# First attention of a two-layer block: score products in 64x64 quadrants, value products on two column halves

### What is the reference?

```python
def _L0_xattn_ref(q, k, v, igate_w, igate_b, fgate_w, fgate_b, out_w):
    ...
    log_f = jax.nn.log_sigmoid(fg)
    cs = jnp.cumsum(log_f, axis=-1)
    diff = cs[..., :, None] - cs[..., None, :]
    ...
    D = jnp.exp(log_D - max_log_D)
    qk = jnp.einsum('bhsd,bhtd->bhst', qh, kh) / jnp.sqrt(jnp.float32(dh))
    C = qk * D
    normalizer = jnp.maximum(jnp.abs(C.sum(-1, keepdims=True)), jnp.exp(-max_log_D))
    h = jnp.einsum('bhst,bhtd->bhsd', C / (normalizer + EPS), vh)
    ...
x = x + jnp.tanh(g_xattn[0]) * _L0_xattn_ref(_layernorm(x, axis=-1), ctx_1024, ctx_1024, ...)
```

### What was edited?

The scores of a tile are four products of 64x64 weights with 256 columns each: row half r holds heads 4r to 4r+3, the batch is c, and the result goes to partition half r xor c of one half bank for each batch. Two tiles (four half banks) are held rather than four, and TensorE's order in turn n becomes scores of n+1, decay of n+2, values of n. The padded keys are gone, with their memsets and loads; the raw values have a buffer of their own, with the feature halves of odd batches crossed as the scores are, and are loaded by 12 transfers that wait for nothing. The value products have weights of 128x64 and 34 columns, one for each mask and batch, the two batches into the two partition halves. ScalarE evicts each tile with two instructions on 128 partitions rather than four on 64. The transposes of the gate sums are split likewise. Left out of the diff are the names of semaphores and two signals.

```diff
@@ -129,7 +129,7 @@
     sm = m.at
     W = DH0 + 1
     QUARTERS, QT = 4, TILES // 4
-    MASKS, SCORE_BANKS, AHEAD = 4, 4, 2
+    MASKS, AHEAD = 4, 2
     ACT_MASKS = 3
     G_ROW, MAX_ROW, K = S, S + 3 * NH0, S + 3 * NH0 + 24
     context = m.C[:, :, :].rearrange("p i f -> p (i f)")
@@ -150,15 +150,11 @@
                 sp.dma_start(context[:, P * QT * k:P * QT * (k + 1)], m.ctx_t[:, P * QT * k:P * QT * (k + 1)]).then_inc(sm.ct_in[k], 16)
             sp.dma_start(m.gate_bias[:, :], m.gate_b.partition_broadcast(P)).then_inc(sm.bias_in, 16)
             sp.dma_start(m.out_w_rows[:, :], m.out_w.partition_broadcast(P)).then_inc(sm.out_w_in, 16)
-
-            for r in range(2):
-                src = m.ctx_t[S * r:S * (r + 1), :].rearrange("p (b t) -> p b t", t=S)
-                for half in range(2):
-                    batches = slice(B // 2 * half, B // 2 * (half + 1))
-                    sp.dma_start(m.k_pad[S * r:S * (r + 1), batches, r, :], src[:, batches, :]).then_inc(sm.keys_in, 16)
-            sp.wait_ge(sm.context_done, 1 + QUARTERS)
             for k in range(QUARTERS):
-                sp.dma_start(m.C[:, quarter(k), :], m.ctx_v[:, quarter(k), :]).then_inc(sm.c_in[k], 16)
+                sp.dma_start(m.V[:, quarter(k), 0:S], m.ctx_v[:, quarter(k), 0:S]).then_inc(sm.c_in[k], 16)
+                for at in range(2):
+                    rows, half = slice(S * (1 - at), S * (2 - at)), slice(S * at, S * (at + 1))
+                    sp.dma_start(m.V[half, quarter(k), S:P], m.ctx_v[rows, quarter(k), S:P]).then_inc(sm.c_in[k], 16)
             sp.wait_ge(sm.sums, 1)
             for k, w in enumerate((m.w_gate, m.w_up)):
                 sp.dma_start(m.gu_raw[:, 3 * k:3 * k + 2, :], w[0:2 * P].rearrange("(c p) f -> p c f", p=P)).then_inc(m.ffn0_loaded, 16)
@@ -187,9 +183,6 @@
         @block.gpsimd
         def _(pool):
             step = Chain(pool, m.const_step)
-            for r in range(2):
-                step.link(pool.memset(m.k_pad[S * r:S * (r + 1), :, 1 - r, :], 0.0))
-            pool.sem_inc(sm.padded, 1)
             step.link(pool.memset(m.ident[:, :], 0.0))
             step.link(pool.affine_select(out=m.ident[:, :], in_=m.ident[:, :], compare_op=ALU.not_equal, fill=1.0,
                                          base=0, pattern=[[-1, P]], channel_multiplier=1))
@@ -245,15 +238,17 @@
 
                 pool.wait_ge(sm.value_mean, k + 1)
                 reach(pool, sm.av_done, QT * (k - 1))
-                heads = [S, QT * NH0, DH0]
+                heads = [S, QT, MASKS, DH0]
                 rows, slot = slice(QT * NH0 * k, QT * NH0 * (k + 1)), slice(QT * NH0 * (k % 2), QT * NH0 * (k % 2 + 1))
-                for r in range(2):
-                    half = slice(S * r, S * (r + 1))
-                    pool.tensor_tensor(m.values[half, slot, r, 0:DH0], m.C[half, quarter(k), :].rearrange("p i (h d) -> p (i h) d", d=DH0),
-                                       m.value_mean[half, rows].unsqueeze(2).to_broadcast(heads), ALU.subtract).then_inc(sm.values, 1)
-                pool.wait_ge(sm.values, 2 * (k + 1))
-
-            pool.wait_ge(sm.values_clear, 2)
+                for at, c in ((0, 0), (1, 0), (0, 1), (1, 1)):
+                    half, r = slice(S * at, S * (at + 1)), at ^ c
+                    out = m.values[half, slot, r, 0:DH0].rearrange("p (i c k) d -> p i c k d", c=2, k=MASKS)[:, :, c]
+                    raw = m.V[half, quarter(k), :].rearrange("p i (c k d) -> p i c k d", c=2, d=DH0)[:, :, c]
+                    mean = m.value_mean[half, rows].rearrange("p (i c k) -> p i c k", c=2, k=MASKS)[:, :, c]
+                    pool.tensor_tensor(out, raw, mean.unsqueeze(3).to_broadcast(heads), ALU.subtract).then_inc(sm.values, 1)
+                pool.wait_ge(sm.values, 4 * (k + 1))
+
+            pool.wait_ge(sm.values_clear, 4)
             values(0)
             values(1)
 
@@ -316,15 +311,16 @@
                 ins.then_inc(sm.q_rest, 1)
 
             def value_mean(k):
-                dve.wait_ge(sm.c_in[k], 16)
+                dve.wait_ge(sm.c_in[k], 48)
                 mean = m.value_mean[:, QT * NH0 * k:QT * NH0 * (k + 1)]
-                step.link(dve.tensor_reduce(mean, m.C[:, quarter(k), :].rearrange("p i (h d) -> p (i h) d", d=DH0), AX, ALU.add))
+                step.link(dve.tensor_reduce(mean, m.V[:, quarter(k), :].rearrange("p i (h d) -> p (i h) d", d=DH0), AX, ALU.add))
                 dve.tensor_scalar(mean, mean, 1.0 / DH0, None, ALU.mult).then_inc(sm.value_mean, 1)
 
 
             step.link(dve.memset(m.values[:, :, :, :], 0.0))
-            for c in range(2):
-                dve.memset(m.values[S * c:S * (c + 1), :, c, DH0:W], 1.0).then_inc(sm.values_clear, 1)
+            for at, c in ((0, 0), (1, 0), (0, 1), (1, 1)):
+                ones = m.values[S * at:S * (at + 1), :, at ^ c, DH0:W].rearrange("p (i c k) w -> p i c k w", c=2, k=MASKS)[:, :, c]
+                dve.memset(ones, 1.0).then_inc(sm.values_clear, 1)
 
             dve.wait_ge(m.gates_loaded, 16)
             dve.tensor_tensor(m.gate_w[:, 1, :], m.gate_w[:, 1, :], m.gate_w[:, 2, :], ALU.add).then_inc(sm.gate_w, 1)
@@ -414,7 +410,9 @@
                 dve.wait_ge(sm.exped, n + 1)
                 dve.wait_ge(sm.scored, n + 1)
                 reach(dve, sm.av_done, n - 1)
-                dve.tensor_tensor(m.c_t[z][:, :], banks[n % SCORE_BANKS], m.decay[n % len(m.decay)][:, :], ALU.mult).then_inc(sm.weighed, 1)
+                product = m.banks[:, 1024 * z:1024 * (z + 1)].rearrange("p (c x) -> p c x", c=2)[:, :, 0:256]
+                dve.tensor_tensor(m.c_t[z][:, :].rearrange("p (c x) -> p c x", c=2), product,
+                                  m.decay[n % len(m.decay)][:, :].rearrange("p (c x) -> p c x", c=2), ALU.mult).then_inc(sm.weighed, 1)
 
             def normalizers(k):
                 z, part = k % 2, slice(QT * NH0 * k, QT * NH0 * (k + 1))
@@ -578,49 +575,55 @@
             pe.matmul(banks[4][:, 0:256], m.cumsum_mat[:, :], m.logf[:, :, :].rearrange("p i h -> p (i h)"), start=True, stop=True).then_inc(sm.summed, 1)
             for order, ready, bank, done in ((1, sm.g_max_order, 5, sm.max_order_turned), (0, sm.g, 7, sm.g_turned)):
                 pe.wait_ge(ready, 1)
-                for r in range(2):
-                    ins = pe.transpose(banks[bank][:, P * r:P * (r + 1)], m.g_nat[:, order, r, :], m.ident[:, :])
+                for c in range(2):
+                    for r in range(2):
+                        at = P * (r ^ c) + S * c
+                        ins = pe.matmul(banks[bank][:, at:at + S], m.g_nat[:, order, r, :], m.ident[:, S * c:S * (c + 1)], start=True, stop=True)
                 ins.then_inc(done, 1)
             pe.wait_ge(sm.gmax, 1)
-            pe.transpose(banks[6][:, 0:P], m.gmax_t[:, 0, :], m.ident[:, :])
-            pe.transpose(banks[6][:, P:2 * P], m.gmax_t[:, 1, :], m.ident[:, :]).then_inc(sm.gmax_turned, 1)
+            for c in range(2):
+                for r in range(2):
+                    ins = pe.matmul(banks[6][S * c:S * (c + 1), P * r:P * (r + 1)], m.gmax_t[:, r ^ c, S * c:S * (c + 1)], m.ident[:, :], start=True, stop=True)
+            ins.then_inc(sm.gmax_turned, 1)
 
             def scores(n):
-                reach(pe, sm.weighed, n - SCORE_BANKS + 1)
+                reach(pe, sm.weighed, n - 1)
                 for c in range(2):
-                    ins = pe.matmul(banks[n % SCORE_BANKS].rearrange("p (k c s) -> p k c s", k=MASKS, c=2)[:, :, c, :],
-                                    m.k_pad[:, 2 * n + c].rearrange("p r t -> p (r t)"),
-                                    m.q_masked[:, :, P * n + S * c:P * n + S * (c + 1)], start=True, stop=True)
+                    keys = slice(P * n + S * c, P * n + S * (c + 1))
+                    for r in range(2):
+                        rows, at = slice(S * r, S * (r + 1)), r ^ c
+                        ins = pe.matmul(banks[2 * (n % 2) + c][S * at:S * (at + 1), 0:256].rearrange("p (k s) -> p k s", k=MASKS),
+                                        context[rows, keys], m.q_masked[rows, :, keys], start=True, stop=True)
                 ins.then_inc(sm.scored, 1)
 
             def decay(n):
                 reach(pe, sm.exped, n - 1)
-                pe.matmul(banks[4 + n % 2], m.decay_l[0:K, n, :], m.decay_r[0:K, :, n % QT, :], start=True, stop=True).then_inc(sm.decayed, 1)
+                pe.matmul(banks[4 + n % 2], m.decay_l[0:K, n, :], m.decay_r[0:K, :, n % QT, :].rearrange("p k (c s) -> p c k s", c=2), start=True, stop=True).then_inc(sm.decayed, 1)
 
             def values(n):
                 pe.wait_ge(sm.weighed, n + 1)
-                pe.wait_ge(sm.values, 2 * (n // QT) + 2)
+                pe.wait_ge(sm.values, 4 * (n // QT) + 4)
                 reach(pe, sm.sums_out, n - 1)
 
                 tile = m.values[:, NH0 * (n % (2 * QT)):NH0 * (n % (2 * QT) + 1), :, :].rearrange("p (c k) r w -> p k c (r w)", c=2)
                 for k in range(MASKS):
```

(28 more changed lines are left out.)

### What does the profiler show before the change?

How to read it: one execution, slowest core, us unless ns; L and a number is a source line. 1 busy time by engine, 2 the same in 40 slices (tenths; PEclk the granted TensorE clock), 3 DMA queues, 4 the chain that set the end, 5 groups by cost and what they waited for, 6 DMA issues and landing times. The chain is left out here.

```text
span 349.2 us, 4754 instructions; the slowest of 8 cores (337.5 to 349.2 us)
## 1 busy us (share of the span) xinstructions
PE 252.4 (72%) x1522; PEld 192.7 (55%) x1522; DVE 235.8 (68%) x550; ACT 178.2 (51%) x393; POOL 113.3 (32%) x153
## 2 busy tenths in 40 slices
PE   0689956699797985015567275797889369999976
PEld 0689853588686874013132042552479337888854
DVE  4799779877888786973969978721920253876750
ACT  1159850377579778425957381450531116757520
POOL 8781041204355525516634100875000000012130
PEclk9999999999999899556986558558955565999995
DMA  3989732100000000000558742198203200600000
GB/s 101 305 185 144 196 108 65 30 2 0 2 0 3 0 1 0 0 3 1 65 169 282 94 82 41 42 202 184 56 2 39 23 1 2 245 0 0 2 0 30
DMA packets 53892, 23.61 MB, mean 68 GB/s; under 512 B 41284, under 2 KB 49324, under 8 KB 53564
## 3 DMA queue, kind: packets, MB, share of 16 engines
q1 hardware_dynamic: 53580, 23.32, 30.1%
q10 hardware_dynamic: 288, 0.00, 0.0%
HBM read 20.09 MB, written 3.23 MB: 67 GB/s over the span
## 5 line engine op out<-in xcount | busy, mean ns | idle before, releaser
L607 PEld LDWEIGHTS banks<-values,c_t 128*128 128x128 f32 x256 | 34.3, 197 | 12.3 <-DVE c_t L417 8.2
L1550 POOL TENSOR_TENSOR KT<-KT,stage_xt 128x512 f32<-128x512 f32 x7 | 9.0, 1290 | 90.2 <-DVE stage_xt L1582 90.2
L607 PE MATMUL banks<-values,c_t 128*128 128x68 f32 x256 | 33.8, 275 | 5.6 <-DVE c_t L417 5.4
L591 PE MATMUL banks<-q_masked,k_pad 128*128 128x256 f32 x128 | 37.5, 421 | 0.0
L417 DVE TENSOR_TENSOR c_t<-banks,decay 128x512 f32<-128x512 f32 x32 | 21.9, 690 | 10.9 <-PE banks L607 6.5
L1634 ACT ACTIVATE W_raw<-banks,b_cols 128x512 f32<-128x512 f32 x32 | 21.1, 685 | 11.1 <-PE banks L1656 9.5
L591 PEld LDWEIGHTS banks<-q_masked,k_pad 128*128 128x128 f32 x128 | 24.1, 208 | 2.7 <-issue 0.3
L684 ACT ACTIVATE decay<-banks 128x512 f32<-128x512 f32 x32 | 19.0, 597 | 12.2 <-PE banks L598 11.9
L252 POOL TENSOR_TENSOR values<-C,value_mean 64x1024 f32<-64x1024 f32 x8 | 15.5, 1936 | 28.5 <-DVE value_mean L322 27.9
L694 ACT ACTIVATE hsq<-banks 64x128 f32<-64x128 f32 x64 | 17.4, 271 | 11.4 <-PE banks L607 10.8
L562 PE MATMUL banks<-gate_w,C 128*128 128x16 f32 x64 | 14.3, 372 | 11.6 <-DMA C<-in_ctx_t_dram 11.6
(11 more groups left out here) (334 smaller groups left out, 674.9 us busy)
## 6 DMA issues: line engine op xcount, KB each, us to landing
X<-in_x_dram SPq DMA_DIRECT2D x4, 512.0 KB, 9.3
C<-in_ctx_t_dram SPq DMA_DIRECT2D x4, 512.0 KB, 10.0
k_pad<-in_ctx_t_dram SPq DMA_DIRECT2D x4, 512.0 KB, 10.5
C<-in_ctx_v_dram SPq DMA_DIRECT2D x4, 512.0 KB, 8.4
W_raw<-in_W_dram SPq DMA_DIRECT2D x1, 2048.0 KB, 14.0
rel_dram<-C SPq DMA_DIRECT2D x8, 256.0 KB, 3.6
W_raw<-rel_dram SPq DMA_DIRECT2D x8, 256.0 KB, 6.3
C<-weight_dram SPq DMA_DIRECT2D x2, 1024.0 KB, 5.9
```

Of the source, the lines that this page charges most:

```text
L591: ins = pe.matmul(banks[n % SCORE_BANKS].rearrange("p (k c s) -> p k c s", k=MASKS, c=2)[:, :, c, :], m.k_pad[:, 2 * n + c].rearrange("p r ...
L607: ins = pe.matmul(banks[6 + n % 2][:, 4 * W * k:4 * W * (k + 1)], m.c_t[n % 2][:, P * k:P * (k + 1)], tile[:, k], start=True, stop=True)
```

### How long did it take before?

| | before |
|---|---|
| median of 3 runs | 351.29 us (351.08 to 356.2) |
| profiled execution, its own time | 350.94 us |
| span of its slowest core | 349.2 us |
| PE busy | 252.4 us (72%) |
| weight loads (PEld) busy | 192.7 us (55%) |
| DVE busy | 235.8 us (68%) |
| ACT busy | 178.2 us (51%) |
| POOL busy | 113.3 us (32%) |

### Faster or slower?

Change in run time: +2.0%.

The change made the kernel slower. It took 358.29 us at the median (355.6 to 359.7, 5 runs) against 351.08 us for the kernel before on the same chips; the ratio is 1.0204 with a 95% interval of 1.0144 to 1.0264. So it is slower beyond the noise, and whether by more than 2% is open. The prediction had been 344.5 us. (The 351.29 us of the first table are the median of the first three of these runs of the kernel before.)

A forecast was written before the change was run, and what follows sets the result against it. The matrix engine bounds the loop before, VectorE after: at best 31 x (2.22 - 1.82) = 12 us gained, a bit over half counted, 7 us, from 351.29 us to 344.5 us, range 340 to 350.5.

The forecast's parts named there:

- TensorE bounds the loop before: 32-tile loop of the first attention: the matrix engine bounds it nearly everywhere, VectorE's side work adds the rest.
- The 2.08 us a tile of 2.22: First-attention loop before: matrix engine needs 0.92 scores, 0.22 decay, 0.94 values, 2.08 us; weighings start 2.22 us apart.
- the four quadrants overlap: Score products of a tile: four 64x64 quadrants overlap, eight records at 66 ns take 0.53 us.
- the column halves gain nothing (0.90 us): Value products of a tile: 16 half-size records for 8, at 56 ns each, take 0.90 us, no gain.
- The tile was forecast at 1.65 us: Matrix engine per tile of the new loop: 0.53 scores + 0.22 decay + 0.90 values = 1.65 us.
- The rival: Value products: half-width record costs 0.118 us, 16 take 1.88, tile 2.63, kernel near 368 us; chance of slower 0.07.
- VectorE would take over as the bound: New loop: VectorE's unchanged work, 0.82 x 2.22 = 1.82 us per tile, exceeds the matrix engine's 1.65 us.
- the sum's silent premise: New tile's matrix engine sum, 1.65 us: durations read from the kernel before were assumed to hold after the change.
- not 7: First-attention loop: gain of 7 us, a bit over half of the 12 us possible at best.
- the 66 ns of a strip: Second attention's 256-column strips: 4.2 us for 64 records, 66 ns each, used as price of a quadrant record.

### Why was the prediction wrong?

The main cause is TensorE's rate. The matrix engine ran most of the changed loop at half pace: the decay product, which the change leaves at its size, took a median of 607 to 610 ns on the eight cores against 381 ns before. The score quadrants do this. With the value products put back at full width the kernel took 380.29 us against 352.02, and every decay product of the loop was slow; with the column-half value products alone it took 350.54 us, and they were fast; and with one unread product of full width added to each tile of the changed kernel, 0.50 us of extra work, it took 345.37 us, with the decay product back at 389 ns. That last run has the changed kernel's order and its two tiles of scores, so these are not the cause by themselves; a kernel with the padded products in the new order was not run.

How it comes about, step by step. TensorE waits 5 to 7 us for a transfer ahead of the loop, in both kernels, and starts it at half pace. In the kernel before, products of full width are followed by the full pace within one tile or two. In the changed kernel a tile lasts 2.61 us at half pace instead of 1.51 at full pace (1.98 before), and six of eight cores needed more than ten tiles to leave it, or never did. Where a core had left it, it mostly fell back behind a wait for VectorE, of 2.56 to 2.86 us on four cores and of 1.23 on one. In the loop of the slowest core this turned 68.8 us into 79.0.

The prediction point by point:

- That TensorE bounds the loop before was right; it is so after the change too. The 2.08 us a tile of 2.22 were read from a tile behind a wait; without a wait a tile takes 1.98 us, so more of the loop before was waiting than the forecast had.
- That the four quadrants overlap was right: eight records took 0.60 us at the full pace, against 0.53 forecast and 0.91 for the padded products. That the price came so near is partly luck. It was the mean of the 32-row strips in the second attention, 66 ns a record; three of their four groups of 16 took 1.15 or 1.16 us and one took 0.69, which is 72 and 43 ns a record.
- That the column halves gain nothing (0.90 us) was too careful: 0.59 us at the full pace. The decay product took 0.32 us from start to start and not 0.22. The tile was forecast at 1.65 us and took 1.51 where TensorE was at full pace. The rival, 0.118 us for a half-width record, was far off: a record took 0.037 us.
- That VectorE would take over as the bound was wrong for this kernel: it was idle 20.9 us ahead of its weighings, waiting for score quadrants.
- The step that failed is the sum's silent premise: it took all durations of the new tile at the pace that the rows of before show at 91 us, with 1.00 in their column for the granted clock. The pace is not fixed for the engine: it went with the program, and within the changed kernel it differed from core to core. The timeline of before had the warning in it: the same products took twice as long at 64 us, behind the wait. And the 66 ns of a strip, a mean over both paces, was used as if it were a price at the full one.

With the pace held by the filler the kernel ends at 345.37 us, near the 344.5 that were predicted without one. So a gain of this size exists, but it isn't the forecast come true. There TensorE still sets the tile, with 1.91 us (VectorE is idle 7.7 us for its scores on core 0, the slowest), and the loop of the slowest core became 4.7 us shorter (64.1 against 68.8) and not 7.

On the rule of the clock: the Trainium skill, "TensorE: Matmul & The Clock Gate", section "What's actually happening", says that the slower rate is the default and that activity releases it. The traces agree as far as the entry goes, behind the wait of 5 to 7 us. Beyond the entry, TensorE busy in the profile was not enough: the loop with the quadrants and full-width value products never left the half pace, with TensorE busy for 30.00 of 30 us.

What stays open is how the chip weighs products of different shapes, and why two cores of eight got up to pace when the unread product was cut into two 64x64 quadrants (389.12 us). A program that enters the loop at the full pace was not tried.

### What carries over to other kernels?

Before splitting products into quadrants or strips, find out at which pace TensorE runs there, and take a product that the change leaves alone as the yardstick: if its duration doubles, the engine has slowed, whatever else moved. Small tiles save cycles and may cost the rate; here, in a loop that is entered behind a wait of some microseconds, that outweighed a quarter of the tile's time (1.98 to 1.51 us). There a product of full width and 240 columns that nobody reads was worth its time (13 us back for 0.5 us a tile). Full width alone isn't enough: four value products of 128x128 weights and 68 columns in each tile didn't bring the pace back (380.29 us). So try it, and look at the yardstick.

### What did the runs show of the hardware that was not expected?

The granted clock of the profile can't be trusted in such a stretch. In the run with the quadrants and full-width value products it reads 1.00 (2.4 GHz) in all three stretches from 65 to 155 us, while the decay product took 606 ns. The changed kernel, core 7, shows the same amount of work at both levels:

```profile
core 7: us, PE busy (x) PEld busy (x) DVE busy (x) ACT busy (x) POOL busy (x), PEclk, DMA share, GB/s
72.00:86.00 14.00, 14.00 (x145) 7.64 (x147) 6.70 (x15) 5.74 (x17) 0.00 (x0) 1.00 0.00 1
98.00:112.00 14.00, 14.00 (x143) 7.64 (x145) 9.00 (x19) 5.74 (x18) 6.20 (x10) 0.50 0.00 1
```

145 and 143 products in 14 us, once with 1.00 in the column and once with 0.50 (1.2 GHz). On core 0 of the same kernel, where the decay product took 0.39 us, 225 products ran in 13 us (70 to 83 us), also with 1.00. The durations tell the pace, the column doesn't; that the half pace is the clock at 1.2 GHz is thus read from equal durations where the column has 0.50, and not shown in every stretch. The Trainium skill, "TensorE: Matmul & The Clock Gate", section "Seeing it yourself", warns that the trace's events of the clock gate have been seen to be unreliable; these two rows agree.

VectorE waited for GpSimd, instruction by instruction. In the kernel with the column halves alone two operations on 64 columns (lines 425 and 426) took 1.93 and 1.94 us while GpSimd ran its two subtractions of about 1.93 us; later in the loop, beside no such subtraction, they took 0.23 and 0.20. GpSimd's subtractions took 1.92 to 2.00 us throughout. In the changed kernel, where they are twice as many and half as long, the same operations (lines 423 and 424 there) took 1.05 and 1.06 us beside some 1.05 us each:

```profile
83.55 1.06 DVE L424 TENSOR_SCALAR den<-den 128x64 f32<-128x64 f32 x1
```

```profile
87.74 1.94 DVE L426 TENSOR_SCALAR den<-den 128x64 f32<-128x64 f32 x1
```

The first line is of the changed kernel, core 0, the second of the kernel with the column halves alone, core 2. The two operations together took 1.76 us less, ahead of a weighing that TensorE waited for. What that alone is worth was not tested.
